# One ScalarE table set loaded ahead of three normalization loops of a language-model tower

### Which function is being tuned?

```python
def _layernorm(x, axis=-1, eps=1e-05):
    m = jnp.mean(x, axis=axis, keepdims=True)
    v = jnp.var(x, axis=axis, keepdims=True)
    return (x - m) / jnp.sqrt(v + eps)
...
    h = h + _L0_attn_ref(_layernorm(h, axis=-1), ...)
```

### What does the change do?

One line is added in each of the three stages, on ScalarE, ahead of the loop: it names the table set that holds Ln and Exp together. In the state-space stage it stands behind the Exp and Sin calls of the setup. Nothing else is touched.

```diff
--- before.py
+++ after.py
@@ -662,6 +662,7 @@
             for s in STREAMS:
                 nc.scalar.sem_inc(S[s].sem, len(SSN))
             act.wait_ge(params_loaded, 16)
+            nc.scalar.preload_act_table_set("natural_log_exp_and_others")
             with act.Fori(0, N) as i:
                 for s in STREAMS:
                     wait_now(act, TE[s], i, "center")
```

### What did one profiled run look like?

How to read it: one execution, slowest core, us unless ns; L and a number is a source line. 1 busy time by engine, 2 the same in 40 slices (tenths; PEclk the granted TensorE clock), 3 DMA queues, 4 the chain that set the end, 5 groups by cost and what they waited for, 6 DMA issues and landing times. The chain is left out here.

```text
span 6865.5 us, 94644 instructions
## 1 busy us (share of the span) xinstructions
PE 5655.7 (82%) x30259; PEld 3950.1 (58%) x30259; DVE 3561.0 (52%) x5222; ACT 3269.1 (48%) x4897; POOL 2342.8 (34%) x1661
## 2 busy tenths in 40 slices
PE   2444454599999999999999999889544899979999
PEld 1121233377777777777777777678411333368888
DVE  2545522355555555555555555456543444457777
ACT  1333332366666666666666666444212334444343
POOL 6676500444445444554545554000022122200000
PEclk9676677799999999999999999999777889999999
DMA  1111112211111111111111110000001000010000
GB/s 36 33 34 27 29 71 99 55 50 48 46 49 49 51 47 46 51 47 52 46 48 50 46 54 26 29 27 18 24 24 59 29 18 18 16 38 9 18 18 12
DMA packets 201291, 265.99 MB, mean 39 GB/s; under 512 B 79840, under 2 KB 84320, under 8 KB 200448
## 3 DMA queue, kind: packets, MB, share of 16 engines
q1 hardware_dynamic: 182176, 243.94, 11.9%
q0 software_dynamic: 18688, 17.07, 1.3%
HBM read 203.15 MB, written 57.74 MB: 38 GB/s over the span
## 5 line engine op out<-in xcount | busy, mean ns | idle before, releaser
L1384 PE MATMUL attn_logits<-attn_psi_high,attn_fq_high 128*128 128x512 f32 (+1 forms) x3072 | 1322.9, 431 | 65.0 <-POOL attn_psi_low L1099 56.6
L1278 DVE TENSOR_REDUCE attn_nmax<-attn_logits 128x1 f32<-128x512 f32 x1024 | 705.4, 689 | 1282.4 <-PE attn_logits L1384 1269.5
L1099 POOL TENSOR_TENSOR attn_psi_low<-attn_psi,attn_psi_high 128x1536 fp32r<-128x1536 f32 x256 | 894.2, 3493 | 1230.4 <-ACT attn_psi_high L1176 1230.4
L1384 PE MATMUL attn_logits<-attn_psi_high,attn_fq_low 128*128 128x512 f32 (+1 forms) x3072 | 1211.3, 394 | 0.0
L1384 PE MATMUL attn_logits<-attn_psi_low,attn_fq_high 128*128 128x512 f32 (+1 forms) x3072 | 1210.3, 394 | 0.0
L1186 ACT ACTIVATE attn_prob<-attn_logits,attn_nmax 128x512 f32<-128x512 f32 x1024 | 702.0, 686 | 824.1 <-DVE attn_nmax L1278 822.9
L1384 PEld LDWEIGHTS attn_logits<-attn_psi_high,attn_fq_high 128*128 128x128 f32 (+1 forms) x3072 | 578.4, 188 | 328.2 <-issue 125.5
L1264 DVE SCALAR_TENSOR_TENSOR attn_psi<-attn_fk,attn_coef_c,attn_psi 128x512 f32<-128x512 f32 (+1 forms) x768 | 699.7, 938 | 102.6 <-POOL attn_fk L1079 51.6
L1384 PEld LDWEIGHTS attn_logits<-attn_psi_high,attn_fq_low 128*128 128x128 f32 (+1 forms) x3072 | 576.7, 188 | 134.9
L1384 PEld LDWEIGHTS attn_logits<-attn_psi_low,attn_fq_high 128*128 128x128 f32 (+1 forms) x3072 | 583.6, 190 | 106.6 <-issue 15.1
L1335 PE MATMUL attn_turning<-sb_params_attn,attn_prob 128*128 128x128 f32 x4096 | 616.8, 272 | 6.2 <-ACT attn_prob L1186 4.3
(11 more groups left out here) (398 smaller groups left out, 9238.5 us busy)
## 6 DMA issues: line engine op xcount, KB each, us to landing
attn_raw<-qk SPq DMA_DIRECT2D x128, 128.0 KB
attn_raw<-qk SPq DMA_DIRECT2D x128, 112.0 KB
tokens<-qkv_qkv SPq DMA_DIRECT2D x16, 768.0 KB, 3.4
attn_raw<-qk SPq DMA_DIRECT2D x128, 96.0 KB
attn_raw<-qk SPq DMA_DIRECT2D x128, 80.0 KB
token_emb<-hash_tables,token_idx POOLq DMA_INDIRECT x512, 2.4
qk<-qkv_qk SPq DMA_DIRECT2D x16, 512.0 KB
attn_raw<-qk SPq DMA_DIRECT2D x128, 64.0 KB
```

Of the source, the lines that this page charges most:

```text
L1099: nc.gpsimd.tensor_tensor(psi_lo[g % 2][:, :, :], psi[g % 2][:, :, :], psi_hi[g % 2][:, :, :].bitcast(F32), ALU.subtract).then_inc(psi_low ...
L1278: nc.vector.tensor_reduce(nmax[:, g % 2, t:t + 1], L[t][:, :], AX, ALU.max, negate=True).then_inc(maxes.sem, 1)
L1384: last = nc.tensor.matmul(L[t][:, :], a[n % 2][0:w, c, tt], b[g % 2][0:w, c, :], start=c == 0 and b is psi_hi and a is fq_high, stop=c == ...
```

### What were the times without the change?

| what | value |
|---|---|
| median of three runs | 6856.32 us (6841.63 to 6884.81) |
| the profiled execution | 6867.06 us, span 6865.5 us |
| busy share: TensorE, VectorE, ScalarE, GpSimd | 82%, 52%, 48%, 34% |
| 900 to 1145 us (qkv and QR): busy TensorE, VectorE, ScalarE | 147.18, 45.58, 90.26 us of 245; granted clock 0.78 |
| 4880 to 5240 us (state space): busy TensorE, VectorE, ScalarE | 161.58, 164.17, 61.75 us of 360; granted clock 0.75 |
| 5240 to 5340 us (second norm, head of causal): the same | 43.37, 16.88, 39.02 us of 100; granted clock 0.70 |
| table loads in the qkv loop, by line | L668 x8, L671 x8, L674 x8, mean 1283 ns |
| table loads in the state-space loop | L1889 x8, L1892 x8, L1895 x8, mean 1283 ns |
| table loads in the second norm loop | L2436 x4, L2439 x4, mean 1283 ns |
| table load of the causal stage | L2097 x1, 1283 ns |

### What was predicted before the run?

No engine was taken as full in the three loops; each round is one relay between engines. Savings of 15.8 (qkv), 15.8 (state space) and 6.2 us (norm) sum to 37.8: 6856.3 - 37.8 = 6818.5, predicted 6819 us, range 6800 to 6843.

### What happened to the run time?

Change in run time: -0.89%.

The changed kernel takes 6788.84 us (6783.16 to 6799.47, four runs) against 6853.65 us (6841.63 to 6884.81, four runs) of the kernel before: a ratio of 0.9911 with a 95% interval of 0.9891 to 0.993. The kernel before scatters by 43 us in its four runs, the changed one by 16 us.

The account below looks back on a forecast made before the run.

Parts of the forecast that it names:

- Which loads cost time: qkv and state-space rounds: load before the square hidden, before Ln partly hidden; 1.97 us gained per round, not 2.57.
- The way to a time that isn't shorter: Loop heads, also reached from their own ends: loads stay, up to three more come, 6860 us; slower by over 1%: 0.02.
- The ground given for this: Attention stage: one named set serves Square, Ln, Exp, Copy and Identity there with one load, so loops need none.
- A round is one relay, so time taken off it comes off in full: Three changed loops: no engine is full, next loads are issued behind stores, so relay time saved shortens the round fully.
- the term of 1.97 us per round: qkv and state-space loops: first Exp starts near 1016.85 instead of 1018.83; 8 rounds each, 15.8 us per loop.
- The sum for the norm stage: Second norm loop: first Exp moves from 5271.25 to near 5269.7, 1.55 us in 4 rounds, 6.2 us.

### Why was the prediction wrong?

The direction was right; the size was not. Forecast were 37.8 us less, measured 64.8 us less (6788.84 against 6853.65 us), and the range began 11 us above the measured time. By the profiles the three changed stages give 57.0 us: about 38 us (15.0, 15.6 and 7.5) because ScalarE no longer loads tables between the steps of the normalization, and about 19 us (6.6 and 12.3) because more of TensorE's matmuls run at the full clock. The forecast had the first part and left out the second.

**Which loads cost time: right.** The forecast said that of the three table loads in a qkv or state-space round the one ahead of the square is hidden, the one ahead of Ln partly hidden behind the variance matmuls, and the one ahead of Exp fully on the path, 1.97 us per round together. TensorE's idle time ahead of the next matmuls fell from 32.5 to 17.5 us in the 8 qkv rounds and from 32.3 to 16.2 us in the 8 state-space rounds: 1.9 and 2.0 us per round. After the change Exp starts 0.63 us behind the last variance matmul; about 0.7 us was assumed. The way to a time that isn't shorter, with loads still placed inside the loops, didn't come about.

The ground given for this, that the attention stage runs Square, Ln, Exp, Copy and Identity under the named set with one load, was read wrongly. The attention stage runs only Ln, Exp and Copy under it; Square and Identity stand in the causal stage, which names the same set and also has one load. The conclusion holds all the same.

The Trainium skill, page "ScalarE: Activation LUTs", section "Table sets: the hidden batching unit", says that one set, `natural_log_exp_and_others`, holds both functions, so that Ln followed by Exp takes one load. The trace agrees: 56 loads in the three loops before, none after.

**"A round is one relay, so time taken off it comes off in full": right, but not all.** The step that failed is the term of 1.97 us per round, which counts only the time that ScalarE gives back and takes the matmuls behind it to last as long as before. They don't. With the loads, TensorE sat idle for 4.1 us between the variance matmuls and the ones behind the norm, and the first of these ran at the lower of its two clock levels. A state-space round shows it: the same 16 passes take 8.83 us after 4.12 us of idle time, with a mean granted clock of 0.57 over the first 3.95 us, and 7.13 us after 2.02 us, with a granted clock of 1.00 throughout. That is the main cause of the miss: by the profiles the changed stages gave 57.0 us (21.6 in qkv, 27.9 in state space, 7.5 in the second norm) instead of 37.8 us. The relay, the chain of steps that hand the data from engine to engine, itself explains 15.0 us of the first (as idle time of TensorE) and 15.6 us of the second (as VectorE's wait for Exp); 6.6 and 12.3 us are left. In the state-space stage they come with the faster matmuls: VectorE's wait for them fell by 13.1 us. In the qkv stage the matmuls behind the norm take 16.0 us less and the Gram matmuls (products of q and k with themselves) 6.6 us more, 9.4 us less together, and longer waits take some of that back (1.4 us ahead of the Gram matmuls, 0.9 us ahead of the first matmuls of a round). In the norm stage 7.5 us stand against 6.2.

This was tried by itself. With every table load kept and four unused matmuls added behind the variance matmuls of each qkv and state-space round, so that TensorE had work while ScalarE loaded, the kernel took 6809.93 us against 6842.41 us: 32.5 us less for more work, with the qkv stage 17.0 and the state-space stage 11.1 us shorter. With no loads in the loops of the qkv and state-space stages but copies of nearly the same length in their place, the kernel took 6827.75 us, and the state-space stage 366.9 us, as before the change (367.2 us), although all its loads were gone. The qkv stage came back only half the way, to 234.4 us (243.8 before, 222.2 after).

The gap's length isn't the whole rule. With the set named in the qkv stage alone, three of its eight rounds had the matmuls behind the norm at 7.0 to 7.1 us and five at 3.84 us, all behind 2.19 us of idle time; the changed kernel had all eight at 3.84 us.

The Trainium skill, page "TensorE: Matmul & The Clock Gate", part 1, describes TensorE's two clock levels as 1.2 and 2.4 GHz, with the lower one as the default and activity as what releases it. The trace agrees with that: behind the 4.12 us gap the weights are loaded every 0.85 us at first and every 0.43 us later in the same group, and where the gap was filled with matmuls all eight rounds took 7.13 us.

**The sum for the norm stage: nearly right, for part of a wrong reason.** Forecast were 6.2 us, measured 7.5 us. The named set did remove its loads, but the set named in the stage ahead does so without it. Without the norm stage's line the changed kernel took 6784.3 us, with a norm stage of 70.9 us and no load in it.

**The rest, 64.8 - 57.0 = 7.8 us: not explained by the change.** The causal stage took 677.4 to 704.5 us in eight profiled executions of eight kernels, all with the same causal code. It took 704.5 and 701.6 us in the kernel before and in the one with the norm line alone, and 677.4 to 684.2 us in the six others, among them one with the kernel before's unchanged state-space and norm stages ahead of it. The record points to which execution was profiled as the source of most of the difference: that of the kernel before took 6867.06 us, 24.7 above the median of its 21 later runs, and that of the kernel with the norm line alone was the slowest of its ten. And the medians don't contain it: the four kernels run beside those 21 runs gained 32.1 (line in the state-space stage alone), 3.4 (in the norm stage alone), 32.5 (gaps filled) and 14.7 us (copies in place of the loads), where their changed stages give 38.3, 4.5, 28.1 and 17.2 us by the profiles. In the execution with 704.5 us the granted clock was 0.89 in a stretch of long rounds and 0.99 in one of short rounds; the views of these stretches (busy us and instructions of TensorE, its weight loads, VectorE, ScalarE and GpSimd, then granted clock, DMA share, GB/s):

```profile
5500.00:5680.00 180.00, 174.01 (x1077) 67.72 (x1078) 74.51 (x101) 70.97 (x118) 40.75 (x78) 0.89 0.05 18
5750.00:5930.00 180.00, 173.55 (x1187) 70.70 (x1190) 84.22 (x115) 77.46 (x128) 44.91 (x85) 0.99 0.05 17
```

TensorE is busy for the same time in both and gets less done in the first (1077 against 1187 matmuls). Medians of the kernel before were 6853.65 us (4 runs), 6842.41 us (21 runs) and 6853.37 us (13 runs, on another chip than the 21); against the second the change is worth 53.6 us. What makes the clock dip there in some executions wasn't found, and whether the changed kernel is spared more often stays open: twice four runs at 6782 to 6799 us are too few to tell.

### What carries over to other kernels?

When a wait on TensorE's path gets shorter, look at the matmuls right behind it as well: if they run at the lower clock after a long idle stretch, a shorter gap can pay a second time, here 13 us on top of 16 in one stage. Where such a gap can't be shortened, matmuls whose results nobody uses can be worth their place; 64 of them took 32.5 us off this kernel. And read which ScalarE table set a loop is entered with: the three loops of Ln and Exp here loaded tables two or three times a round, and none once the shared set was there on entry. In the norm loop it made no difference whether its own stage or the one ahead had put it there.

### What did the runs show that was not expected?

- Unused work made the kernel faster: 6809.93 against 6842.41 us with four 128x512 matmuls more per round in 16 rounds, and all table loads kept.
- Busy time on TensorE is not a constant of the program: 13.1 us of it in the state-space stage went away because of a change on ScalarE.
- The clock gained in one place can be lost in the next. In the qkv stage the matmuls behind the norm fell from 46.7 to 30.7 us, but the Gram matmuls behind them rose from 37.1 to 43.7 us, since there they ran in part at the lower clock (5.5 us a round in all eight rounds, where it was 3.84 us in four and 5.4 to 5.5 us in four before); with the gap filled both groups were fast (30.7 and 33.9 us). The groups after the change:

```profile
L719 PE MATMUL qkv_ps<-qkv_qkv 128*128 128x128 f32 x256 | 43.7, 352 | 13.1 <-DVE qkv_qkv L656 13.1
L712 PE MATMUL qkv_ps<-sb_params_qkv,qkv_xn 64*128 64x192 f32 x256 | 30.7, 336 | 17.5 <-DVE qkv_xn L649 17.5
```

- The loop that follows inherits the table set. With the set named in the state-space stage alone, the norm stage, which nobody touched, went from 78.3 to 70.7 us and had no load left.
- A square needed its own load in the qkv and state-space loops (8 each) and none in the norm loop, before any change. A likely reason, not tried by itself, is that the norm loop follows a loop that ends with Exp, as each of its own rounds does, while the state-space loop follows a Sin and the qkv loop another stage's functions.
